# Expert layer of a vision tower: the order of the first-layer matmuls within a block, and their start and stop flags

## The diff under test

The three full-height products of both banks are issued in one run, then the 64-row products of the three slices. The start flag (which clears) is set on the first matmul into each bank only, the stop flag on the last one into each bank only. The calls of a block, their operands and the signals stay as they are in number.

```diff
+                banks = [HID[(first + j) % len(HID)] for j in range(2)]
+                parts = [slice((half * HU + k) * P, (half * HU + k + 1) * P) for k in range(HU)]
                 for k in range(HU):
-                    part_ = slice((half * HU + k) * P, (half * HU + k + 1) * P)
-                    o = [HID[(first + j) % len(HID)][:, k * T:(k + 1) * T] for j in range(2)]
                     for j in range(2):
-                        mm(o[j], w1a[:, 2 * pair + j, part_], h2T[:, 0, :], True, False)
+                        mm(banks[j][:, k * T:(k + 1) * T], w1a[:, 2 * pair + j, parts[k]], h2T[:, 0, :], k == 0, False)
+                for k in range(HU):
                     for j in range(2):
                         q = slice(REST * j, REST * j + REST)
-                        ins = mm(o[j], w1b[q, pair, part_], h2T[q, 1, :], False, True)
+                        ins = mm(banks[j][:, k * T:(k + 1) * T], w1b[q, pair, parts[k]], h2T[q, 1, :], False,
+                                 k == HU - 1)
                         if k == HU - 1:
                             ins.then_inc(hid_mm, 1)
```

## What the kernel has to compute

```python
h2 = _ln(x, ln2_g, ln2_b).reshape(B * S, D)            # D = 192
...
cw = (one_hot(sel, E) * wts[..., None]).sum(axis=1)    # E = 8 experts, 2 weights a token that are not zero
res = jnp.zeros_like(h2)
for e in range(E):
    he = jax.nn.gelu(h2 @ w1[e] + b1[e], approximate=False)   # 192 -> 768
    res = res + cw[:, e:e + 1] * (he @ w2[e] + b2[e])         # 768 -> 192
return x + res.reshape(B, S, D)
```

## The kernel as it stood

| what | value |
|---|---|
| time, three runs | 161.27 us median (160.99 to 162.78) |
| span of the profiled execution, slowest core | 159.3 us (cores 156.4 to 159.3) |
| TensorE busy, matmul / weight load | 132.9 us (83%) / 102.2 us (64%) |
| VectorE / ScalarE / GpSimd busy | 81.7 / 59.3 / 37.4 us |
| `bank<-h2T,w` matmuls (both heights) | 192 instructions, 25.4 us |
| `bank<-h2T,w` weight loads (both heights) | 192 instructions, 20.0 us, 187 ns the mean of one |
| `bank<-w,he` matmuls | 96 instructions, 17.2 us |
| `he` gelus on ScalarE | 48 instructions, 13.3 us |
| chain that ended last, by engine | PE 51%, DVE 18%, issue 14%, ACT 7% |
| granted TensorE clock, dies 0 and 1 | 0.942 and 0.947 |

### One profiled run, no edit

One profiled execution on the slowest core, in us unless ns is written; L12 is line 12 of the kernel. 1 busy time (PEld: TensorE's weight loads), 2 busy tenths in 40 slices (PEclk: granted clock), 3 DMA queues, 4 the chain that ended last, 5 costly groups with the idle time before them and its releaser, 6 DMA issues.

```text
span 159.3 us, 2434 instructions; the slowest of 8 cores (156.4 to 159.3 us)
## 1 busy us (share of the span) xinstructions
PE 132.9 (83%) x914; PEld 102.2 (64%) x920; DVE 81.7 (51%) x208; ACT 59.3 (37%) x175; POOL 37.4 (23%) x42
## 2 busy tenths in 40 slices
PE   8665896989999999999999998985089549979980
PEld 2421484755755677888888894962088449949960
DVE  0049966525572610110111025479999999636862
ACT  3043110642461444343134420789667670002210
POOL 1029214204102200000000001008959990010001
PEclk9999789999999999999999999999758985799998
DMA  4899999999999999971000000000000000000000
GB/s 134 214 306 326 250 242 217 333 393 308 345 353 343 290 223 203 182 197 67 0 0 0 0 4 0 0 0 0 0 4 0 0 2 0 0 0 4 2 0 25
DMA packets 5179, 19.78 MB, mean 124 GB/s; under 512 B 968, under 2 KB 1616, under 8 KB 4464
## 3 DMA queue, kind: packets, MB, share of 16 engines
q1 hardware_dynamic: 5168, 19.63, 43.8%
HBM read 19.53 MB, written 0.10 MB: 123 GB/s over the span
## 4 chain that ended last, share of the span: by engine, by line
PE 51%; DVE 18%; issue 14%; ACT 7%; DMA 5%; POOL 2%; SPq 1%; POOLq 0%; DVEq 0%; ACTq 0%
PE bank L330 50%; DVE w L1133 8%; DMA late<-in_tok_w 5%; ACT w L812 4%; DVE early L873 3%; POOL rstd L1244 2%; DVE st L894 1%; ACT early L725 1%; DVE w L1145 1%; DVE half_b L909 1%; DVE h L899 1%; DVE mv L896 0%; ACT w L798 0%; POOLq L99 0%; ACT w L792 0%
## 5 line engine op out<-in xcount | busy, mean ns | idle before, releaser
L330 PE MATMUL bank<-w,cst 128*128 128x128 f32 x96 | 17.7, 353 | 9.3 <-DVE w L1145 9.3
L330 PE MATMUL bank<-h2T,w 128*128 128x128 f32 (+1 forms) x192 | 25.4, 308 | 0.0
L1244 POOL TENSOR_TENSOR rstd<-ve,half_neg 128x1 f32<-128x1 f32 x7 | 3.9, 565 | 90.9 <-DVE ve L904 78.5
L1304 POOL TENSOR_TENSOR w<-b_sb,w 128x512 f32<-128x512 f32 x11 | 21.3, 1960 | 12.4 <-ACT b_sb L803 10.0
L330 PEld LDWEIGHTS bank<-w,cst 128*128 128x128 f32 x96 | 16.1, 258 | 11.2 <-DVE w L1145 11.2
L330 PEld LDWEIGHTS bank<-h2T,w 128*128 128x128 f32 (+1 forms) x192 | 20.0, 187 | 5.0
L759 ACT ACTIVATE he<-bank,cst 128x128 f32<-128x128 f32 x48 | 13.3, 376 | 22.0 <-PE bank L330 22.0
L330 PE MATMUL bank<-const-bfloat16-1.0 128*128 128x512 bf16 x66 | 19.0, 411 | 2.2 <-ACT zraw L825 1.1
L1133 DVE TENSOR_TENSOR_SCAN w<-w 128x512 f32<-128x512 f32 x12 | 19.2, 1598 | 0.0
L1042 DVE SCALAR_TENSOR_TENSOR acc<-bank,cw,acc 128x192 f32<-128x192 f32 x8 | 3.3, 418 | 28.5 <-PE bank L330 28.5
L330 PE MATMUL bank<-w,he 128*128 128x192 f32 x96 | 17.2, 332 | 0.0
(11 more groups left out here) (207 smaller groups left out, 165.8 us busy)
## 6 DMA issues: line engine op xcount, KB each, us to landing
w<-in_w SPq DMA_DIRECT2D x4, 1152.0 KB, 26.9
w<-in_w1a SPq DMA_DIRECT2D x4, 768.0 KB, 23.8
late<-in_tok_w SPq DMA_DIRECT2D x6, 480.0 KB, 9.8
late<-in_f SPq DMA_DIRECT2D x2, 864.0 KB, 27.6
w<-in_w1b SPq DMA_DIRECT2D x4, 384.0 KB, 24.1
qkv_w<-in_qkv SPq DMA_DIRECT2D x2, 432.0 KB, 15.0
f_w<-in_f SPq DMA_DIRECT2D x1, 864.0 KB, 29.1
xdt_wT<-in_xdt_wT SPq DMA_DIRECT2D x1, 576.0 KB, 14.3
```

The costliest lines, as they stand in the source:

```text
L330: return nc.tensor.matmul(o, l, r, start=first, stop=last)
L1244: G.tensor_tensor(rstd[:, n:n + 1], ve[:, n:n + 1], half_neg[:, n:n + 1], ALU.pow).then_inc(rstd_ready, 1)
L1304: G.tensor_tensor(hs[n % HS][:, :].rearrange("p (j t) -> p j t", j=SG), b_sb[g][:, :].rearrange("p (j t) -> p j t", j=SG), du[:, c, :].uns ...
```

## Timing with the edit

| | before | after |
|---|---|---|
| time, median of the runs | 161.55 us (160.99 to 162.78, 4 runs) | 155.76 us (154.85 to 157.64, 4 runs) |
| spans of the 8 cores, profiled execution | 156.4 to 159.3 us | 150.6 to 152.6 us |
| head: start to the first expert product | 51.63 to 53.84 us | 52.14 to 54.13 us |
| expert stage: from there to the transpose of `h3` | 44.27 us on every core | 37.98 us on every core |
| tail: from there to the end | 60.46 to 61.3 us | 60.36 to 61.72 us |

A forecast was written before the change was run, and what follows sets the result against it. TensorE was taken as the limit of the expert stage. Gaps of 3.8 us plus two thirds of the long-run extra (up to 0.30 us a block) were put at about 5.1 us saved, giving 156.2 us, range 154.6 to 158.4.

The forecast's parts named there:

- TensorE alone sets the stage: Expert stage: the chain of waits runs through TensorE's matmuls for 35.27 us, so all a block gains shows at the end.
- The gap of 0.12 us at each change: Weight loads idle 0.12 us per change of height; four fewer save 0.48 us a block, 3.8 us over eight blocks.
- The starts within a long run: Weight loads come closer together within a long run, saving up to 0.30 us a block more; two thirds taken.
- 64-row products go on two at a time in a long run: Within a block: if 64-row loads continue as two every 0.12 us, they save a like 0.12 us.
- The way to a slower kernel, a lower clock later: Later stages get a lower clock; two more half-clock slices give back 8 us, about 164 us; chance of slower 0.02.

## Review

### Why the prediction was right, and which term of it was mis-sized

The main cause of the measured gain is the number of times that TensorE goes between 128-row and 64-row products, each worth 0.196 us. A block (three slices of the hidden layer, of two experts) had six such changes and has two; over eight blocks that is 32 fewer, and 32 x 0.196 = 6.3 us, the 6.29 us that the expert stage lost (44.27 to 37.98 us on every core). The price is not only this difference divided by 32: with two slices grouped and the third by itself, which makes four changes a block, the stage took 41.13 us, halfway.

- **TensorE alone sets the stage, so a block's gain shows in full: held.** The stage lost 8 x 0.78 = 6.24 us of its blocks and 6.29 us in all. ScalarE still waits 15.7 us for it.
- **The gap of 0.12 us at each change, four fewer a block, 3.8 us: held as a part.** The gap is still 0.12 us after the change, now at 65.23 to 65.35. A saving of the gap alone would make a block of four changes 2.84 us; it took 2.69.
- **The starts within a long run, up to 0.30 us a block or 2.4 us in all, of which I took two thirds: this term was mis-sized, and its sum was wrong.** Two thirds of 2.4 are 1.6 us, which with the 3.8 of the gaps make 5.4 and not the 5.1 of the forecast; 5.1 holds only about half of the term. The term then came in full. The twelve full-height loads took 1.31 us where 1.29 was worked out (1.47 before), the twelve 64-row ones 0.75 where it was 0.78 (0.90 before): 0.16 + 0.15 = 0.31 us a block. That is why 6.29 us left the stage. No row had called for a part of the term only.
- **The assumption in it, that 64-row products go on two at a time in a long run: held.** They alternate between the two halves of the array. With all of one half put before the other, the run of twelve loads took 1.07 us and not 0.75, and the stage 40.57 us.
- **The way to a slower kernel, a lower clock later: did not come.** The tail behind the stage took 60.46 to 61.3 us before and 60.36 to 61.72 after.
- **The forecast time, 156.2 us (154.6 to 158.4), against 155.76 measured.** That the two lie 0.4 us apart is in part luck, as the stage gave 1.2 us more than the 5.1 forecast. By the medians the kernel gained 5.8 us, by the ratio 6.6; the head ahead of the stage scatters by 2 us from core to core and the slowest core counts, so the time shows the stage's 6.29 us only to within that.

Two other explanations were tried and fell. With only the start and stop flags changed, the ratio was 1.001 (0.9956 to 1.0064) and the stage 44.27 us. And with the old order, slice by slice, but every 64-row product made full-height, a block took 2.68 us where it was 3.08; so it isn't mainly that the second product of a slice comes soon after its first. The equal steps from six changes to four to two say the same, as that distance grew unevenly over them (2, 2, 2 products, then 4, 4, 2, then 6, 6, 6).

The Trainium skill (TensorEngine Tiling (Array Packing), Key Properties) says that a change of tiling mode, other than one of tile within the mode, drains TensorE, and that different tiles can load weights and multiply in parallel. The traces agree with both: 0.196 us for each change of height, none visible for going from rows 0 to 63 to rows 64 to 127, and twelve 64-row loads in 0.75 us alternating against 1.07 us one half after the other. (Each half also had a PSUM bank of its own, and no run here separates the two.)

### What to carry to other kernels

Where a contraction is split into a full-height and a part-height piece, count how often TensorE goes from one height to the other, and issue all products of one height for as many PSUM regions as can be held open, alternating the part-height ones between the halves of the array. Price it by the idle time of the weight loads at the change plus the start and end of each run, which together were 0.196 us here, not by the idle time alone (0.12 us). The fine windows of weight loads show both before anything is built, and here, where the path was TensorE alone, their sum came at its full value.

### What the runs showed that was not expected

- A part-height product can be dearer than a full-height one with twice the rows. With six changes of height a block took 3.08 us; with all 24 instructions at full height and none, 2.68 us; with 64-row products in one run, 2.30 us.
- The cost of a change is linear and steady: 0.196 and 0.197 us for each in two steps of 16, the same on all eight cores.
- Weight loads for rows 64 to 127 began while the last ones for rows 0 to 63 were still under way, without any alternation in the program: the windows show four loads at once around 66.36 us, where a run in one half shows two.
- A full-height weight load came each 0.102 us in a run of twelve, and each 0.112 us in a run of 24. Twelve second-layer products took 1.95 us behind those 24, and 2.06 us behind a block that ends in 64-row products. Both stay open.
